# Two window-attention blocks on one core: token-major attention output and 64-column tiles in the second block

## The edit

The values are stored with two more columns of ones for each pair of heads (V = 34 columns), the turned probabilities become the weights in tiles of 64 columns (one window's queries each), and the values the moving operand. The mix then has the attention output token-major, unscaled, beside the sums of the exponentials. VectorE takes the reciprocals of these sums and scales the output; TensorE turns the output (a third user of `psT`), and VectorE copies it to `mixedT`. The reduction of the probabilities on VectorE and their scaling on GpSimd are left out. The projection and the second MLP product (fc2) take their 128 token columns as two tiles of 64. The turning of the MLP input stands ahead of the mix, no longer between two halves of fc2, and that of the input behind fc2. The input's high and low parts are made by GpSimd from `xT`, where ScalarE and VectorE made them.

```diff
+V = 2 * D + 2
...
+one = sb('one', [DIM, 1])
...
-v_heads = sb('v_heads', [128, 2, WINDOWS, BANDS, HB, 32])
+v_heads = sb('v_heads', [128, 2, WINDOWS, HP, V])
...
-total_of = sb('total', [128, 2, 2 * heads])
-inv_total = sb('inv_total', [128, 2, 2 * heads])
+inv_total = sb('inv_total', [128, PAIRS * HP, 2])
+mixed = sb('mixed', [128, PAIRS, DIM])
...
 def own_heads(buffer, odd):
-part = v_heads[odd * HALF:odd * HALF + WIN, buffer, 0, 0, 0, odd * D:(odd + 1) * D]
-return bass.AP(part.tensor, part.offset, [list(part.ap[0]), [HB * 32, WINDOWS * BANDS], [32 + 2 * D, HB], [1, D]])
+part = v_heads[odd * HALF:odd * HALF + WIN, buffer, :, :, odd * D:(odd + 1) * D]
+return part.rearrange('r w n d -> r (w n) d')
...
+    nc.gpsimd.memset(one[:], 1.0)
...
+    for odd in range(2):
+        for buffer in range(2):
+            ones = v_heads[odd * HALF:(odd + 1) * HALF, buffer, :, :, 2 * D + odd]
+            nc.vector.memset(ones.rearrange('r w n -> r (w n)'), 1.0)
...
-            pe.wait_ge(did['mixedT'], upto(g + d - 1))
-            for w in range(WINDOWS):
-                p, half = divmod(w, 2)
-                for band in range(BANDS):
-                    last = nc.tensor.matmul(psO[32 * band:32 * band + 32, w * WIN:(w + 1) * WIN], v_heads[:, parity(d), w, band, 0, :], probT[:, p, band, half * HALF:half * HALF + WIN], start=True, stop=True)
+            pe.wait_ge(did['mixed'], upto(g + d - 1))
+            for p in range(PAIRS):
+                for hp in range(HP):
+                    for rows in range(0, TT, HALF):
+                        last = nc.tensor.matmul(psO[rows:rows + HALF, (p * HP + hp) * V:(p * HP + hp + 1) * V], probT[:, p, hp, rows:rows + HALF], v_heads[:, parity(d), 2 * p + rows // HALF, hp, :], start=True, stop=True)
...
+    def turn_mixed(d):
+        if exists(g + d, groups):
+            pe.wait_ge(did['mixed'], upto(g + d))
+            pe.wait_ge(did['xT_whole'], upto(g + 1))
+            for p in range(PAIRS):
+                last = nc.tensor.transpose(psT[0:DIM, p * TT:(p + 1) * TT], mixed[:, p, :], ident[0:TT, 0:TT])
+            last.then_inc(did['mixed_turned'], 1)
...
     def turn_probs(d, p):
...
-            pe.wait_ge(did['prob_scaled'], upto(g + d, p, PAIRS))
+            pe.wait_ge(did['prob'], upto(g + d, p, PAIRS))
...
     def values(d, bank):
...
-            pe.wait_ge(did['xT'], upto(g + d))
+            pe.wait_ge(did['xT_whole'], upto(g + d))
...
-                last = nc.tensor.matmul(psM[0:TT, bank, p * DIM:(p + 1) * DIM], mixedT[0:DIM, parity(d), p * TT:(p + 1) * TT], w_proj[0:DIM, :], start=True, stop=True)
+                for rows in range(0, TT, HALF):
+                    last = nc.tensor.matmul(psM[rows:rows + HALF, bank, p * DIM:(p + 1) * DIM], mixedT[0:DIM, parity(d), p * TT + rows:p * TT + rows + HALF], w_proj[0:DIM, :], start=True, stop=True)
...
-    def output(d, h, bank):
+    def output(d, bank):
...
-            for p in (2 * h, 2 * h + 1):
+            for p in range(PAIRS):
...
-                    last = nc.tensor.matmul(psM[0:TT, bank, p * DIM:(p + 1) * DIM], hid[:, c, p * TT:(p + 1) * TT], w_fc2[:, c, :], start=c == 0, stop=c == CHUNKS - 1)
-            if h == 1:
-                last.then_inc(did['fc2_made'], 1)
+                    for rows in range(0, TT, HALF):
+                        last = nc.tensor.matmul(psM[rows:rows + HALF, bank, p * DIM:(p + 1) * DIM], hid[:, c, p * TT + rows:p * TT + rows + HALF], w_fc2[:, c, :], start=c == 0, stop=c == CHUNKS - 1)
+            last.then_inc(did['fc2_made'], 1)
...
     def turn_x(d):
...
-            pe.wait_ge(did['x1T_low'], upto(g - 4))
-            pe.wait_ge(did['xT'], upto(g + d - 1))
+            pe.wait_ge(did['x1T_low'], upto(g - 3))
...
     def turn_x1(d):
...
-            pe.wait_ge(did['xT'], upto(g + 2))
-            pe.wait_ge(did['x1T_low'], upto(g + d - 1))
+            pe.wait_ge(did['mixedT'], upto(g - 2))
...
+    turn_mixed(-2)
...
+    turn_x1(-3)
...
-    turn_x(2)
...
-    output(-4, 0, A)
-    turn_x1(-3)
-    output(-4, 1, A)
+    output(-4, A)
+    turn_x(2)
...
-    def copy_mixed(d):
-        if exists(g + d, groups):
-            act.wait_ge(did['mixed_made'], upto(g + d))
-            act.wait_ge(did['proj_made'], upto(g + d - 2))
-            nc.scalar.activation(mixedT[0:DIM, parity(d), :], psO[0:DIM, 0:NT], ACT.Copy).then_inc(did['mixedT'], 1)
...
     def spread_values(d, bank):
...
-                made = psM[rows, bank, 0:WINDOWS * HP * D].rearrange('r (w n d) -> r w n d', n=HB, d=D)
+                made = psM[rows, bank, 0:WINDOWS * HP * D].rearrange('r (n d) -> r n d', d=D)
...
-            nc.scalar.activation(xT[0:DIM, parity(d), 0:NT], psT[0:DIM, 0:NT], ACT.Copy)
...
-    def high_x(d):
-        if exists(g + d, groups):
-            act.wait_ge(did['q_made'], upto(g + d - 2))
-            nc.scalar.activation(xT_high[:, parity(d), :], psT[0:DIM, 0:NT], ACT.Copy).then_inc(did['xT'], 1)
+            nc.scalar.activation(xT[0:DIM, parity(d), 0:NT], psT[0:DIM, 0:NT], ACT.Copy).then_inc(did['xT_whole'], 1)
...
-    copy_mixed(-1)
+    high_x1(-3)
...
-    copy_x(2)
-    high_x(2)
...
-    high_x1(-3)
...
+    copy_x(2)
...
-    def total(d, h):
-        if exists(g + d, groups):
-            dve.wait_ge(did['prob'], upto(g + d, 2 * h + 1, PAIRS))
-            nc.vector.tensor_reduce(total_of[0:QT, h, :], prob[0:QT, 2 * h:2 * h + 2, :, 0:WIN].rearrange('q p h k -> q (p h) k'), AX.X, ALU.add).then_inc(did['total'], 1)
-            dve.wait_ge(did['total'], upto(g + d, h, 2))
-            dve.wait_ge(did['prob_scaled'], upto(g + d - 1, 2 * h + 1, PAIRS))
-            nc.vector.reciprocal(inv_total[0:QT, h, :], total_of[0:QT, h, :]).then_inc(did['inv_total'], 1)
+    def scale_mixed(d):
+        if exists(g + d, groups):
+            dve.wait_ge(did['mixed_made'], upto(g + d))
+            dve.wait_ge(did['mixed_turned'], upto(g + d - 1))
+            made = psO[:, 0:PAIRS * HP * V].rearrange('p (n c) -> p n c', c=V)
+            nc.vector.reciprocal(inv_total[:, :, :], made[:, :, 2 * D:V]).then_inc(did['inv_total'], 1)
+            dve.wait_ge(did['inv_total'], upto(g + d))
+            out = mixed[:, :, :].rearrange('p w (n o d) -> p (w n) o d', o=2, d=D)
+            nc.vector.tensor_tensor(out, made[:, :, 0:2 * D].rearrange('p n (o d) -> p n o d', d=D), bcast(inv_total[:, :, :], 3, D), ALU.mult).then_inc(did['mixed'], 1)
...
-    def low_x(d):
-        if exists(g + d, groups):
-            dve.wait_ge(did['xT'], upto(g + d))
-            dve.wait_ge(did['q_made'], upto(g + d - 2))
-            nc.vector.tensor_tensor(xT_low[:, parity(d), :], xT[0:DIM, parity(d), 0:NT], xT_high[:, parity(d), :].bitcast(F32), ALU.subtract).then_inc(did['xT_low'], 1)
+    def copy_mixed(d):
+        if exists(g + d, groups):
+            dve.wait_ge(did['mixed_turned'], upto(g + d))
+            dve.wait_ge(did['proj_made'], upto(g + d - 2))
+            nc.vector.tensor_copy(mixedT[0:DIM, parity(d), :], psT[0:DIM, 0:NT]).then_inc(did['mixedT'], 1)
...
+    copy_mixed(-2)
...
+    low_x1(-3)
...
-    total(0, 0)
-    low_x1(-3)
...
-    total(0, 1)
...
-    low_x(2)
+    scale_mixed(-1)
...
-    def scale_probs(d, p):
-        if exists(g + d, groups):
-            pool.wait_ge(did['inv_total'], upto(g + d, p // 2, 2))
-            pair = prob[0:QT, p, :, 0:WIN]
-            nc.gpsimd.tensor_tensor(pair, pair, bcast(inv_total[0:QT, p // 2, p % 2 * heads:(p % 2 + 1) * heads], 2, WIN), ALU.mult).then_inc(did['prob_scaled'], 1)
...
+    def high_x(d):
+        if exists(g + d, groups):
+            pool.wait_ge(did['xT_whole'], upto(g + d))
+            pool.wait_ge(did['q_made'], upto(g + d - 2))
+            nc.gpsimd.tensor_tensor(xT_high[:, parity(d), :], xT[0:DIM, parity(d), 0:NT], bcast(one[:, :], 1, NT)[:, :, 0], ALU.mult).then_inc(did['xT'], 1)
...
+    def low_x(d):
+        if exists(g + d, groups):
+            pool.wait_ge(did['xT'], upto(g + d))
+            nc.gpsimd.tensor_tensor(xT_low[:, parity(d), :], xT[0:DIM, parity(d), 0:NT], xT_high[:, parity(d), :].bitcast(F32), ALU.subtract).then_inc(did['xT_low'], 1)
...
+    power_x1(-3)
+    norm_x1(-3)
...
-    power_x1(-3)
-    norm_x1(-3)
-    scale_probs(0, 0)
-    scale_probs(0, 1)
...
-    scale_probs(0, 2)
-    scale_probs(0, 3)
+    high_x(2)
+    low_x(2)
```

More of the change, by code:

```diff
@@ L79 @@
     "top": "greatest score of each query and head", "shifted": "scores less their top",
-    "prob": "exponentials", "total": "their sums, for two pairs", "prob_scaled": "exponentials times 1 / sum",
+    "prob": "exponentials",
     "prob_turned": "exponentials turned in psP", "probT": "... and in SBUF",
     "mixed_made": "a pair's exponentials times values, and their sums, in psO",
+    "mixed": "attention output, token-major, in SBUF", "mixed_turned": "... and feature-major in PSUM",
     "log_total": "logarithm of the sums of two pairs", "inv_total": "1 / sum, for two pairs", "mixedT": "two pairs' attention output, feature-major in SBUF",
```

(3 more changed lines are left out.)

## The computation

```python
def _L1_conv_ref(x, g1, b1, w_qkv, b_qkv, w_proj, b_proj, g2, b2, w_fc1, b_fc1, w_fc2, b_fc2):
    DIM_OUT, HEADS, HEAD_DIM, WS, HIDDEN = 96, 6, 16, 8, 384
    ...
    shortcut = x
    xn = layernorm(x, g1, b1)
    windows, Hp, Wp = window_partition(xn, WS)          # windows of 8 x 8 tokens
    qkv = jnp.einsum('bhwc,cd->bhwd', windows, w_qkv) + b_qkv
    q, k, v = ...                                       # 6 heads of 16
    attn = jnp.einsum('bnhd,bmhd->bhnm', q * (1.0 / jnp.sqrt(jnp.float32(HEAD_DIM))), k)
    attn = jax.nn.softmax(attn, axis=-1)
    out = jnp.einsum('bhnm,bmhd->bnhd', attn, v).reshape(Bw, h, w, DIM_OUT)
    attn_out = jnp.einsum('bhwc,cd->bhwd', out, w_proj) + b_proj
    x = shortcut + window_unpartition(attn_out, ...)
    h = layernorm(x, g2, b2)
    h = jax.nn.gelu(jnp.einsum('bhwc,cd->bhwd', h, w_fc1) + b_fc1, approximate=False)
    h = jnp.einsum('bhwc,cd->bhwd', h, w_fc2) + b_fc2
    return x + h
```

## The kernel as it stood

| what | value |
|---|---|
| time, median of three runs | 7314.36 us (7313.62 to 7322.36) |
| span of the profiled execution | 7322.4 us (its own time 7322.36 us) |
| busy over the whole span: PE, DVE, ACT, POOL | 7021.7, 6310.8, 6294.8, 5480.1 us |
| busy in the stretch 4600 to 7000 us (second block) | PE 2269.71, weight load 1832.37, DVE 2108.84, ACT 1907.38, POOL 1822.55 us |
| granted clock in that stretch | 1.00 |
| DMA share, GB/s in that stretch | 0.18, 44 |

### One profiled run, no edit

The page is one execution under the profiler, slowest core; times in us unless marked ns, Lnnn a source line. Parts: engine busy times, 40 slices in busy tenths (PEclk is TensorE's granted clock), DMA queues, the critical chain, the costliest instruction groups (busy, mean ns, idle before and its releaser), DMA issues. The chain is left out here.

```text
span 7322.4 us, 312543 instructions
## 1 busy us (share of the span) xinstructions
PE 7021.7 (96%) x110894; PEld 5453.8 (74%) x110894; DVE 6310.8 (86%) x13114; ACT 6294.8 (86%) x11444; POOL 5480.1 (75%) x6349
## 2 busy tenths in 40 slices
PE   6999999999999999999999995999999999999998
PEld 4777777777777777777777774777777777777777
DVE  5888888888888888888888885888888888888886
ACT  5999999999998999999999995877887877877877
POOL 3777777777777777777777775777777777777776
PEclk9999999999999999999999997999999999999999
DMA  0111111111111111111111111111111111111111
GB/s 21 29 30 30 30 29 30 29 29 30 30 30 29 30 30 29 30 30 30 29 30 30 30 26 27 44 44 44 44 44 44 44 44 43 44 44 44 45 44 36
DMA packets 367610, 252.62 MB, mean 34 GB/s; under 512 B 271816, under 2 KB 347336, under 8 KB 366152
## 3 DMA queue, kind: packets, MB, share of 16 engines
q1 hardware_dynamic: 366154, 233.04, 12.4%
HBM read 78.64 MB, written 77.07 MB: 21 GB/s over the span
## 5 line engine op out<-in xcount | busy, mean ns | idle before, releaser
L879 POOL TENSOR_TENSOR swin_score<-swin_score,swin_top 113x588 f32<-113x588 f32 x1024 | 1203.1, 1175 | 744.2 <-DVE swin_top L751 743.5
L622 ACT ACTIVATE swin_probT<-swin_ps_probs 128x339 f32<-128x339 f32 x2048 | 922.0, 450 | 198.7 <-PE swin_ps_probs L479 177.4
L479 PE MATMUL swin_ps_probs<-swin_ident,swin_prob 113*128 113x113 f32 x6144 | 991.8, 270 | 6.7 <-ACT swin_probT L622 6.7
L1564 POOL TENSOR_TENSOR plain_prob<-plain_prob,plain_inv_total 128x384 f32<-128x384 f32 x784 | 634.4, 830 | 450.1 <-DVE plain_inv_total L1477 450.1
L479 PEld LDWEIGHTS swin_ps_probs<-swin_ident,swin_prob 113*128 113x128 f32 x6144 | 667.9, 141 | 355.1 <-issue 320.7
L746 DVE TENSOR_TENSOR swin_score<-swin_ps_scores,swin_bias_tab 113x588 f32<-113x588 f32 x1024 | 777.9, 760 | 175.1 <-PE swin_ps_scores L469 173.8
L751 DVE TENSOR_REDUCE swin_top<-swin_score 113x12 f32<-113x588 f32 x1024 | 769.0, 751 | 0.2
L628 ACT ACTIVATE swin_prob<-swin_score 113x588 f32<-113x588 f32 x1024 | 719.0, 702 | 5.8 <-POOL swin_score L879 2.9
L782 DVE SCALAR_TENSOR_TENSOR swin_x<-swin_y,swin_y_rstd,swin_x_res 98x96 f32<-98x96 f32 x1024 | 601.7, 645 | 0.8 <-POOL swin_y_rstd L897 0.7
L1289 PE MATMUL plain_ps_dense<-plain_w_fc,plain_hid 128*128 128x96 f32 x4704 | 589.1, 275 | 2.2 <-ACT plain_hid L1362 2.2
L493 PEld LDWEIGHTS swin_ps_mixed<-swin_probT,swin_v_heads 128*32 128x32 f32 x24576 | 422.3, 109 | 222.2 <-issue 145.7
(11 more groups left out here) (188 smaller groups left out, 20880.6 us busy)
## 6 DMA issues: line engine op xcount, KB each, us to landing
swin_k_heads<-swin_k_hat SPq DMA_DIRECT2D x1024, 36.8 KB
plain_x_in<-between_blocks SPq DMA_DIRECT2D x784, 48.0 KB, 2.2
plain_k_heads<-plain_k_hat SPq DMA_DIRECT2D x392, 96.0 KB, 2.1
out_dram<-plain_x SPq DMA_DIRECT2D x784, 48.0 KB
swin_x_in<-in_x SPq DMA_DIRECT2D x224, 136.5 KB
between_blocks<-swin_x SPq DMA_DIRECT2D x224, 136.5 KB
swin_x_in<-in_x SPq DMA_DIRECT2D x224, 19.5 KB
between_blocks<-swin_x SPq DMA_DIRECT2D x224, 19.5 KB
```

What stands on the lines that cost most here:

```text
L479: last = nc.tensor.transpose(psP[:, n * QT:(n + 1) * QT], prob[0:QT, p, 2 * hp:2 * hp + 2, :].rearrange('p h k -> p (h k)'), ident[0:QT, 0 ...
L622: nc.scalar.activation(to, psP[:, 0:3 * QT], ACT.Copy).then_inc(did['probT'], 1)
L879: nc.gpsimd.tensor_tensor(view, view, bcast(top[0:QT, p % 2, :], 2, WIN), ALU.subtract).then_inc(did['shifted'], 1)
L1564: nc.gpsimd.tensor_tensor(pair, pair, bcast(inv_total[0:QT, p // 2, p % 2 * heads:(p % 2 + 1) * heads], 2, WIN), ALU.mult).then_inc(did['p ...
```

## A guess before measuring

TensorE's own list and its two short waits were taken to set the end: -0.6 - 0.2 + 0.6 + 0.05 - 0.2 = -0.35 us a group, 196 times, about -70 us, giving 7245 us, range 7150 to 7345.

## Timing with the edit

The kernel needs nearly the same time, 0.44% less.

The changed kernel took 7284.77 us (median of four, 7282.27 to 7288.19) against 7317.44 us for the kernel before in the same sitting: a ratio of 0.9956, 95% interval 0.9942 to 0.997, or 33 us less. Over 196 groups that is 0.17 us a group, where 0.35 had been forecast.

The account below looks back on a forecast made before the run.

Parts of the forecast that it names:

- two short waits: TensorE's waits in the second block: probabilities' copy, 0.43 us a group, to be filled by the transpose; MLP input's low part, 0.19.
- GpSimd has slack: Second block: VectorE, ScalarE and GpSimd have slack and lose work; GpSimd trades four scalings for two wide operations.
- fc2: Second MLP product: a pair of 64-column tiles takes 95 to 100 ns in place of 125, saving 0.6 us a group.
- the wait for the MLP input's low part: TensorE's wait in the second block, 0.19 us a group, goes because that input is turned much earlier; -0.2 us.
- Projection: Projection in two 64-column tiles: 1.03 us for 8 instructions before, saves 0.2 us a group.
- Mix: Mix of values by probabilities loads 64 columns instead of 32: 1.6 us against 1.02, +0.6 us a group.
- Third transpose: Added turning on TensorE, about 0.48 us, stands in the 0.43 us wait for the probabilities' copy; only 0.05 paid.
- The way to the other side: 64-column tiles do not stream together at 96 columns; mix and transpose paid in full, +0.4 us a group; slower 0.19.

## Afterwards

### Why the prediction was wrong: the gains were there, and two waits that the new order made took most of them

- **Main cause.** The prediction gave 7245 us, 70 less than before; 7285 came, 33 less. It held that the end is set by TensorE's own list and its two short waits, and looked for no new ones. That step failed. In the changed kernel TensorE waits 0.42 us in each of the 196 groups for ScalarE to copy the values out of the PSUM bank that fc2 (the second MLP product) needs, and 0.19 us on average for the transfer that spreads the keys: 0.61 us a group, 120 us. With fc2 put ahead of the projection in the other bank, and GpSimd's residual of the input issued earlier, both waits were gone and the kernel took 7138.5 us, 146 less than the change and 180 less than before. That is more than the 120 us of idle time, since a wait also takes away the overlap of successive steps, 0.07 to 0.17 us from one step to the next.
- **Luck.** The miss of 40 us is small only because two errors stood against each other. Without the two waits TensorE's steps gained 180 us, 0.92 us a group, where 0.35 was forecast; the waits that were not forecast took 146 us of it. The time without them, 7138.5 us, lies below the range of 7150 to 7345 us.
- **How the first wait came about.** Before, the turning of the input (0.48 us) and the projection (0.87 us) stood between values and fc2, and ScalarE had time to copy. The change moved the turning behind fc2. The projection's 0.85 us was then all the cover for a copy that takes 0.99 us (two activations) and starts only when the values are done. The diff showed the move, and the trace of the kernel before had the copy, two activations of 0.485 us.
- **How the second came about.** The prediction said that GpSimd has slack. It has (76% busy before, 70% after), but its order counts: the residual of the input releases the next load, and the keys' spread stands behind that load in the transfer queue. The residual went behind the MLP input's normalisation, 2.9 us of work. With the residual put ahead of the input's normalisation, and nothing else changed, the kernel took 7254.8 us and had no such wait. Slack of an engine in percent says nothing about the time at which one of its results is due.
- **One wait hid behind the other.** Removing only the wait for the values' copy gave 7241.3 us, since the keys' wait grew from 0.19 to 0.59 us a group; removing only the keys' wait gave 7254.8 us, with the wait for the values' copy still at 0.42 us. Single gains of 44 and 30 us became 146 together.
- **fc2: right.** The forecast was that 64-column tiles save 0.6 us in fc2 and that another 0.19 us goes with the wait for the MLP input's low part; measured from the start of fc2 to the start of the next step, 3.00 us became 2.13, -0.87. The reading that two column tiles load and stream together fits: an instruction with 64 weight columns and 96 moving ones took 44 ns, where 48 to 50 had been assumed.
- **Projection: mis-sized.** Forecast -0.2 us; measured 0.87 to 0.85 without the wait behind it, and 0.76 with fc2 moved ahead of it. The forecast took the length in the timeline, 1.03 us, which overlaps the next step; from start to start it had been 0.87.
- **Mix: mis-sized the other way.** The mix of the values by the probabilities was forecast at +0.6 us; measured 1.03 to 1.42, +0.4, or 30 ns an instruction instead of 33. The distance from the values to the next step also fell, from 1.07 to 0.95 us, which was not forecast; their own length went only from 1.14 to 1.12, and the step behind them, now of 64 columns, starts earlier.
- **Third transpose: right.** The forecast was that it costs 0.48 us and fills the wait of 0.43 us for the probabilities' copy. It costs 0.37 us, and the key and query products with the wait behind them fell from 2.25 to 1.64 us (1.75 with both new waits gone). The wait of 0.22 us a group for such a copy that the changed kernel still has stands elsewhere, between the first MLP products: the chain over ScalarE takes 2.18 us there before and after, so what TensorE saved inside it, 0.13 us in the turning of the probabilities, was not gained.
- **The way to the other side** was that narrow tiles would not run together at 96 columns, for 7395 us. It did not come: with both waits gone, going back to 128 columns in fc2 and projection cost 191 us. Its price was also added up wrongly. It says that the transpose is paid in full, but +0.4 us a group is 0.6 + 0.05 - 0.2, with the transpose almost free; in full it is 0.6 + 0.48 - 0.2, about +0.9 us.

### What to carry to other kernels

When steps are moved to another place in an engine's list, write down for each shared buffer what now stands between its last reader and its next writer, with the reader's time: that sum would have shown a copy of 0.99 us behind 0.85 us of cover. Follow each result of an engine with slack to what it releases, through the transfer queue too, since a queue served in order ties a transfer to the one ahead of it. When two waits are suspected, remove them together as well as singly, and price a step only in a kernel where no wait stands near it: the same edit showed 94 us with the waits and 191 us without.

### What the runs showed of the hardware

Halving the weight columns of a float32 matmul instruction more than halved its price. With 128 rows and 96 moving columns, 24 instructions of 128 weight columns took 2.76 us, 115 ns each; 48 instructions of 64 columns in two alternating column tiles took 2.00 us, 42 ns each. The same moving columns are streamed twice, in 0.72 of the time. No run has 64-column instructions that all go to one tile, so how much of this comes from the two tiles taking turns is not shown.

The Trainium skill, in "TensorE: Matmul & The Clock Gate", section "LDWEIGHTS (loading the stationary operand)", gives the weight load as columns / 1.2 ns, which makes an estimate of 107 ns for 128 columns and of 53 ns for 64. By that rule the trace agrees at 128 columns, where 115 ns is near the load alone; at 64 the measured 42 ns is below one load, so by the same rule the two tiles' loads overlap. The Trainium skill says so in "TensorEngine Tiling (Array Packing)", section "Key Properties": "Different tiles can execute LdWeights and Matmul in parallel". The trace agrees.

The Trainium skill, in "TensorEngine Tiling (Array Packing)", section "PSUM Bottleneck", says that after a fourfold speedup by tiling the copy out of PSUM may become the bottleneck. The wait of 0.42 us here is a wait for such a copy, though it came from the order of the steps: another order of two steps and their banks removed it.

A load of four transfers kept SyncE's queue for 3.62 us, 0.9 us each, against about 14 us of period; that made the order in this queue matter.

After TensorE had been idle for 3.01 us, its granted clock was 0.50 (1.2 GHz instead of 2.4) over the next 5 us, and 48 instructions that take 1.12 us at full clock took 2.00 us.
